# Scatter transfers spread over two attention pairs, and the first pair takes the maxima units that stood alone

## The diff under test

The scatters start at pair 26 instead of 34, and a group now has two pairs: one transfer in every odd step, four a pair. A group's rows are loaded in step 3 of the pair that comes one and a half pairs before its first transfer. The units inside the projections start at group 5 (44 units), none stand alone, and the first pair takes 13 units a double step (52), so that the lead after it is 64 as before. `max_rows(1)` and `place_rows(1)` move to the later double steps of the first pair, and the units of pair 2 are now taken one by one instead of partly two by two.

```diff
--- before.py
+++ after.py
@@ -35,17 +35,18 @@
 EPS = 1e-5
 
 AHEAD = 64
-FIRST = 4
+FIRST = 5
 PAIR_AT = (2, 6, 11, 13)
 V_AT = 10
 NPAD = 8
 UNITS = (0, 2, 5, 7)
 CUTS = (0, 352, 672, 2 * 512)
 ORDER = "SuSuSuPSuSuSuPSuSuP"
+ORDER0 = "SuuSuuSuuPSuSuuSuPSuuSuP"
 DOUBLE = (2, 6, 10, 14)
 KMAX, KEXP = 52, 54
 NPT = 8
-SCAT_AT = 34
+SCAT_AT = 26
 
 SEMS = (
 
@@ -137,9 +138,6 @@
                     for i in range(2):
                         self.load_pair(r, 2 * (g - PAIR_AT[r]) + i)
         self.begin_heads()
-        while n < AHEAD:
-            self.max_unit(n)
-            n += 1
         for s in range(8 * NPAIR):
             n = self.attention(s, n)
             if s % 8 == 0 and NPAIR - 5 <= s // 8 < NPAIR - 2:
@@ -214,7 +212,7 @@
         r, kc = divmod(s, 8)
         if s % 2 == 0:
             i = v = 0
-            for c in ORDER:
+            for c in ORDER if r else ORDER0:
                 if c == "S":
                     if r < NPAIR:
                         self.scores(r, kc + i // 4, i // 2 % 2, i % 2)
@@ -224,23 +222,26 @@
                         self.max_unit(n)
                         n += 1
                 else:
-                    if v == 1 and kc == 0 and r + 1 < NPAIR:
+                    if v == 1 and kc == (0 if r else 4) and r + 1 < NPAIR:
                         self.max_rows(r + 1)
                     if s >= 2:
                         self.values(*divmod(s - 2, 8), v)
                     v += 1
             if kc == 0:
                 self.next_pair(r)
+            elif kc == 6 and r == 0:
+                self.place_rows(1)
             elif kc >= 4 and r >= 1:
                 self.heads(r - 1, kc // 2 - 1)
         if r % 2 == 0 and r // 2 < NE + 2 and kc == 1:
             self.pack_expert(r // 2)
         if s % 2 and s // 2 < NBLK:
             self.clear_slots(s // 2, 32 * r + 4 * kc)
-        if SCAT_AT <= r < SCAT_AT + NG:
-            self.scatter_rows(r - SCAT_AT, kc, 32 * r + 4 * kc)
-        if kc == 7 and SCAT_AT - 1 <= r < SCAT_AT + NG - 1:
-            self.load_group(r - SCAT_AT + 1)
+        g, half = divmod(r - SCAT_AT, 2)
+        if 0 <= g < NG and kc % 2:
+            self.scatter_rows(g, 4 * half + kc // 2, 32 * r + 4 * kc)
+        if kc == 3 and half == 0 and 0 <= g + 1 < NG:
+            self.load_group(g + 1)
         if r % 8 in (3, 5) and r < NPAIR - 8:
             if kc == 1:
                 self.load_v(r // 8 + 1, r % 8 // 4)
@@ -256,7 +257,7 @@
         for i in range(4):
             if 1 <= r and r + 3 < NPAIR:
                 self.load_pair(r + 3, i)
-            if i == 1 and r + 1 < NPAIR:
+            if i == 1 and 1 <= r and r + 1 < NPAIR:
                 self.place_rows(r + 1)
         if r >= 2:
             self.heads(r - 2, 3)
@@ -921,7 +922,7 @@
                 r, u = divmod(n, 32)
                 hh, i, half = 1 - u // 2 % 2, u // 4, u % 2
                 bank = ring.bank("max", n) if bank is None else bank
-                if u // 2 not in DOUBLE or n < AHEAD:
+                if u // 2 not in DOUBLE or r < 3:
                     self.w.wait_ge("mxmm", n + 1)
                     self.e.reduce_max(mx[:, r % 2, hh, i, half:half + 1], ps[:, bank, :], AX.X).then_inc(sem["mxred"], 1)
                 elif half:
```

## The computation

```python
xn = _layernorm(x)                                   # x: 8 x 1024 x 256, float32
scores = einsum('bqhd,bkhd->bhqk', Q, K) * scale + alibi
attn = softmax(scores); out = einsum('bhqk,bkhd->bqhd', attn, V) @ Wo + bo
top_logits, idx = top_k(xn @ Wg, 2); probs = softmax(top_logits)
h = silu(xn @ W1[e]) * (xn @ W2[e]);  y = sum over the two e of probs * (h @ W3[e])
y = y + (silu(xn @ Ws1) * (xn @ Ws2)) @ Ws3
x + out + y
```

## The kernel as it stood

| what | value |
|---|---|
| median of three runs | 2491.1 us |
| profiled execution, its own time | 2494.68 us |
| its span | 2492.7 us |
| granted TensorE clock over the span | 0.984 |
| TensorE busy | 2425.7 us (97%) |
| VectorE busy | 2016.6 us (81%) |
| ScalarE busy | 1714.0 us (69%) |
| GpSimd busy | 1037.0 us (42%) |
| chain that ended last | PE 75%, DVE 18%, issue 3%, POOL 2%, ACT 1% |

### One profiled run, no edit

The page is one execution under the profiler, slowest core; times in us unless marked ns, Lnnn a source line. Parts: engine busy times, 40 slices in busy tenths (PEclk is TensorE's granted clock), DMA queues, the critical chain, the costliest instruction groups (busy, mean ns, idle before and its releaser), DMA issues.

```text
span 2492.7 us, 52126 instructions
## 1 busy us (share of the span) xinstructions
PE 2425.7 (97%) x20122; PEld 1606.0 (64%) x20122; DVE 2016.6 (81%) x3273; ACT 1714.0 (69%) x3274; POOL 1037.0 (42%) x994
## 2 busy tenths in 40 slices
PE   7899999999999999999999999999999999999999
PEld 5675444444444444344444446999999988888887
DVE  7787999999999999888999983777777765554444
ACT  4344888888888998778889997777777753333222
POOL 3232454444222247666642233333333334444444
PEclk9898999999999999999999999999999999999999
DMA  8795454544222235455432233777777744444332
GB/s 290 267 322 200 138 163 137 166 150 144 77 75 84 85 94 164 133 149 148 142 92 81 75 121 121 237 240 239 241 241 241 239 143 109 120 116 114 102 102 85
DMA packets 220263, 385.53 MB, mean 155 GB/s; under 512 B 53892, under 2 KB 141124, under 8 KB 210644
## 3 DMA queue, kind: packets, MB, share of 16 engines
q1 hardware_dynamic: 181744, 219.30, 28.8%
q0 software_dynamic: 37184, 162.09, 20.4%
q10 hardware_dynamic: 1088, 0.79, 0.1%
HBM read 250.15 MB, written 142.54 MB: 158 GB/s over the span
## 4 chain that ended last, share of the span: by engine, by line
PE 75%; DVE 18%; issue 3%; POOL 2%; ACT 1%; DMA 0%; SPq 0%; DVEq 0%; POOLq 0%; ACTq 0%
PE ps L496 73%; DVE mx L926 11%; DVE mx L929 4%; PE ps L509 2%; POOL Xs L1259 1%; POOL sq L1215 1%; DVE xn L900 0%; DVE stats L865 0%; DVE qkL L916 0%; DVE XL L908 0%; SPq L1381 0%; DVE mT L939 0%; ACT qkH L766 0%; DMA xt<-in_x 0%; POOL rstd L1154 0%
## 5 line engine op out<-in xcount | busy, mean ns | idle before, releaser
L926 DVE TENSOR_REDUCE mx<-ps 128x1 f32<-128x512 f32 x1552 | 960.0, 682 | 32.6 <-PE ps L496 31.0
L496 PE MATMUL ps<-OPS 54*128 54x512 f32 (+1 forms) x4096 | 799.4, 453 | 36.0 <-DVE mx L926 21.3
L496 PEld LDWEIGHTS ps<-OPS 52*128 52x128 f32 (+1 forms) x4096 | 386.0, 187 | 520.9 <-ACT pta L781 195.9
L781 ACT ACTIVATE pta<-ps 128x512 f32<-128x512 f32 x1024 | 540.8, 597 | 113.5 <-PE ps L496 107.1
L781 ACT ACTIVATE ptb<-ps 128x512 f32<-128x512 f32 x1024 | 538.7, 599 | 79.9 <-PE ps L496 72.0
L496 PE MATMUL ps<-OPS,WB 128*128 128x256 f32 (+1 forms) x2268 | 363.5, 312 | 3.0 <-DVE VB L1070 1.6
L496 PEld LDWEIGHTS ps<-OPS,WB 128*128 128x128 f32 x2268 | 310.4, 180 | 32.3 <-issue 3.4
L496 PE MATMUL ps<-pta,VB 128*32 128x352 f32 (+1 forms) x4096 | 310.2, 399 | 0.1
L929 DVE TENSOR_REDUCE mx<-ps 128x2 f32<-128x1024 f32 x248 | 301.9, 1217 | 1.4 <-PE ps L496 1.4
L496 PE MATMUL ps<-ptb,VB 128*32 128x352 f32 (+1 forms) x4096 | 300.7, 388 | 0.0
L496 PE MATMUL ps<-OPS,WB0c 128*128 128x256 f32 (+3 forms) x1440 | 257.9, 330 | 2.9 <-issue 2.0
(11 more groups left out here) (155 smaller groups left out, 3009.2 us busy)
## 6 DMA issues: line engine op xcount, KB each, us to landing
OPS<-QKh SPq DMA_DIRECT2D x512, 64.0 KB
Xs<-zero POOLq DMA_DIRECT2D x71, 256.0 KB, 3.0
xr<-Xs SPq DMA_DIRECT2D x71, 256.0 KB, 5.2
Ys<-VB SPq DMA_DIRECT2D x71, 256.0 KB, 5.0
QKh<-qkH SPq DMA_DIRECT2D x16, 1024.0 KB, 7.0
QKl<-qkL SPq DMA_DIRECT2D x16, 1024.0 KB, 8.8
OPS<-QKl SPq DMA_DIRECT2D x256, 64.0 KB
asum<-Sd SPq DMA_DIRECT2D x64, 256.0 KB
```

What stands on the lines that cost most here:

```text
L496: return self.e.matmul(o, l, r, start=start, stop=stop)
L781: self.e.activation(pt(m)[:, half * GT:(half + 1) * GT], ps[:, n % 3, :], ACT.Exp).then_inc(sem["exp"], 1)
L926: self.e.reduce_max(mx[:, r % 2, hh, i, half:half + 1], ps[:, bank, :], AX.X).then_inc(sem["mxred"], 1)
```

## Expected

The prediction took VectorE's maxima to pace TensorE, except where late GpSimd casts and a projection operand wait lose time. It summed -30 - 10 + 1 = -39 us to 2452 us, range 2442 to 2468.

## Measured

The edit saved 1.5% of the run time.

The changed kernel takes 2451.62 us (median of four runs, 2450.59 to 2453.55), the kernel before in the same comparison 2490.48 us (2483.11 to 2493.11): the ratio is 0.985, 95% interval 0.9827 to 0.9872. The profiled spans are 2448.5 us after and 2492.7 us before, 44.2 us apart.

What follows compares the result with a forecast made beforehand.

Steps and rivals of the forecast that it cites:

- its last term: First pair of the kernel: its 52 single units were counted to cost plus 1 us in all.
- The rival in the prediction: Scatters: any scatter costs a pair 2.1 us; 32 pairs lose 67 us, not 33; time 2515 us; 0.03 for slower.
- The scatter term: Scatter pairs: GpSimd reaches the casts in time, giving back 30 of 33 us excess.
- the window that I summed: Scatters before the change: 16 pairs from 914.6 to 1254.9 us, 340.3 us in all, 21.3 each.
- my mean for undisturbed pairs: After the scatters: twelve pairs from 1254.9 to 1485.3 us take 230.4 us, 19.2 each.
- the 0.1 us a pair that I set aside for overlap: Scatters: allowance of 0.1 us a pair over 32 pairs because transfers overlap the pairs for longer.
- The projection term: Projections: starting units in group 5 avoids TensorE's 11.4 us operand wait; minus 10 us, as transfers may eat some.
- The first pair: 52 single units in one go: 32.5 against 32.1 us, plus 1 us counted; TensorE's clock stays up, doesn't pace it.
- the forecast of 33.1: First pair's forecast length: 32.1 us for the 16 units alone and the pair before, with plus 1 us counted.
- my three terms: Scatters -30 us, projections -10 us, first pair +1 us; sum -39 us.

## Looking back

### Why the prediction was right in its sum and wrong in its last term

**What set the time.** The kernel went from 2490.48 to 2451.62 us. The main cause is that GpSimd no longer delays VectorE while the sorted rows are written: with that part of the change alone the kernel took 2456.53 us against 2488.77, its span 35.9 us less. Before, GpSimd had in a pair eight indirect transfers (about 1.3 us each with their pause), a reciprocal (3.0), the scaling (1.3), the three small operations on the maxima (0.8) and a load (0.8), 16.3 us of work, and then a wait for the rows of the group, 4.5 us on average and up to 5.8. These are one of the transfers and the reciprocal in its timeline (start us, us, engine, line, operation):

```profile
1095.87 0.96 POOL L1259 DMA_INDIRECT Xs<-xr,slot  x1 [0.30 <-PE ps L496]
1096.85 2.96 POOL L1215 TENSOR_TENSOR sq<-sq,mone 128x16 f32<-128x16 f32 x1
```

That makes 21 to 22 us, an estimate from the trace, where an undisturbed pair takes 19.2. GpSimd came late to the casts of the maxima, VectorE stood still 21.2 us over eleven pairs, and the pairs took up to 23.5 us.

**Which half of it does that.** Either. With the rows loaded half a pair earlier and eight transfers a pair left in place the kernel took 2458.09 us; with the transfers spread over two pairs and the load left late, so that GpSimd still waited 29.5 us in all for rows (67.7 before), 2457.2 us. In both the transposes of that stretch stand 19.18 or 19.19 us apart. With eight transfers and no wait GpSimd had about 3 us a pair to spare, as the sum of 16.3 us says. This is a budget and not a price for each transfer. The rival in the prediction, that any pair with scatters loses 2.1 us whatever their number, is refuted: 32 pairs with four transfers lose nothing.

**The scatter term was a little too small.** I took back 30 of 33 us. In the traces the loss was 35.9 us, since one more slow pair, up to 1276.69 us, lay behind the window that I summed, and all of it came back. (That slow pair of 21.77 us stood in my mean for undisturbed pairs, with the short last one of 16.78; that the mean still came out at 19.2 is chance.) By the medians the scatter part is worth 32.2 us, near the forecast; the 0.1 us a pair that I set aside for overlap did not occur. Of the 35.9 us the trace shows 21.2 as VectorE's direct wait. Another 9.2 us are VectorE's waits for TensorE's products (8.1 and 1.1 between 915 and 1257 us): behind the longer waits the granted clock went to 0.50 for about 7 us (1.2 instead of 2.4 GHz), here after the wait that ends at 1038 us:

```profile
1042.00:1046.00 4.00, 4.00 (x32) 1.29 (x28) 3.08 (x4) 2.50 (x5) 1.27 (x1) 0.50 0.92 235
1046.00:1050.00 4.00, 4.00 (x44) 1.85 (x40) 3.23 (x5) 3.15 (x6) 1.42 (x2) 0.99 0.59 156
```

What remains was not assigned.

**The projection term was too small.** I forecast -10 us for the first unit's wait on its operands and kept back some for transfers that could collide. The group concerned fell from 25.1 to 10.8 us, 14.4 us less. Of this 11.4 us are the wait itself; the rest fits the half clock of the 5 us behind it (TensorE starts again at 74.9 us and the clock is 0.50 up to 80) and the four units that left this group. A second hole at 186 us, where TensorE had stood 2.35 us for a maximum and the clock then averaged 0.66 over four us, disappeared too (3.5 us). The projections end 17.3 us earlier. That second hole was in the trace of before, and I had not looked for it. It was not always so large: three other runs with the same projections took 13.0 to 13.2 us for that group and not 15.3. That it went away is measured; by what path was not tested. With only the start of the units moved by a group and nothing else changed, the kernel took 2477.93 us against 2488.77 and had both gains.

**The first pair was wrong.** I wrote that the pair costs 1 us more, that the clock should stay up and that it doesn't pace the pair. The pair with its 52 units took 40.7 us where the 16 units alone and the pair had taken 32.1: 8.6 us, not 1. VectorE's own work was as I had it, 0.60 us a unit. But the clock fell to 0.50 at 208 us, over five us after the projections had ended, and stayed there to 245 us; at half clock the pair's scores, values and units take longer on TensorE than VectorE's work. The count behind it: in the second and third double step VectorE is busy 8.88 of 11.70 and 8.17 of 11.20 us and TensorE all the time. The clock had not stayed up in the kernel before either: there it was 0.50 from about 223 to 240 us, behind the start of the 16 units alone, and its trace showed that. What the change made longer is this stretch, 37 us instead of 17. In an execution with 33 more products in that pair the clock came back by 222 us and the pair took 34.9 us, 1.8 us above the forecast of 33.1. So the failed step is the clock and not the count of work. With 20 units left alone in front of the pair the same work took 35.3 us, 5.4 us less than in the change's order: the clock was at 0.50 there too, for 24 us, but VectorE waited only 2.3 us for TensorE, against 7.1.

By the Trainium skill, TensorE: Matmul & The Clock Gate, section "What's actually happening", a monitor sets the array's clock by how busy the engine has been recently. The trace agrees in that the fall comes when VectorE's pace leaves TensorE 11 products in 4 us, against 27 in the last 4 us of the projections. But with the first 13 products of the pair doubled TensorE had 22 products and was counted busy 3.96 us from 203 to 207 us, and the clock fell at 207 all the same. Nor does the trace show the return that the rule suggests: the rows count TensorE busy 4.00 of 4.00 us for 35 us at 0.50. There the measurement decides.

**Why the sum held.** The spans moved by -44.2 us where my three terms gave -39, and the medians by -38.9: the profiled execution of before took longer than most (2494.68 against a median of 2490.48), that of after 1 us less than its median. In the spans the missed first pair (+7.6 against the forecast) was covered by the projections (-7.3) and the scatters (-5.9). The sum holds because these misses cancel; that it agrees to within a microsecond is luck.

### What to carry to other kernels

Add up what a helper engine must do and wait for in one period of the pacing engine: here about 21 to 22 us against 19.2 cost 36 us of span, and either of two reliefs removed all of it. When the first work on freshly transferred operands holds up its engine (here 11.4 us), start that work a stage later and compare the whole stage, not the wait: it fell by 14.4 us. Where another engine is meant to pace TensorE, look up in the trace of before what clock was granted there, and work out TensorE's load at half clock as well: here it did not fit with 13 units a double step, and merging the units into the pair cost 5.4 us against leaving 20 of them alone.

### What the runs showed of the hardware

- TensorE's granted clock stayed at 0.50 for 37 us in which it was counted busy all the time (208 to 245 us), while after VectorE's waits in the scatters it was back at 1.00 within about 7 us. Doubling the 13 products of the first 12 us did not keep it up; with 33 doubled over the pair it was back by 222 us in the one of four executions whose trace was kept. What decides it is open.
- An indirect transfer holds GpSimd for 1.0 us (median 970 ns before, 1026 ns after) but lands 3.0 us after its issue in the median of the kernel before (2.4 to 6.7). By the Trainium skill, Perfetto Trace Analysis, section "DMA Instruction — SWDGE (GPSIMD)", the profiled end of such an instruction is that of writing the descriptors and not of moving the data. The trace agrees, and it is the 1.0 us, 1.3 with the pause behind it, that enters GpSimd's sum.
- The DMA traffic of the scatters did not lengthen a pair by itself: 19.19 us at a DMA share of 0.42 with four transfers a pair, and 19.19 at 0.54 with eight and only the load earlier.
